# Convolution loads over two DMA queues, residual load after them, in a fused ConvNeXt block and window graph layer

### What is the reference?

```python
def _L0_conv_ref(x, conv_w, conv_b, ln_g, ln_b, w1, b1, w2, b2, layer_scale):   # x: 32x24x56x56 f32
    h = conv_7x7_depthwise(x, conv_w) + conv_b
    h = (h - mean_over_channels) * rsqrt(var_over_channels + eps) * ln_g + ln_b
    h = gelu(h @ w1 + b1)                      # 24 -> 96
    h = (h @ w2 + b2) * layer_scale            # 96 -> 24
    return h + x

def _L1_conv_ref(x, ...):                      # on windows of 8x8 pixels
    y = affine(conv1x1(x, fc1_w, fc1_b), fc1_s, fc1_t)
    idx = top_9_nearest_by_cosine(nodes(y))    # in each window
    feat = concat(x_i, x_j - x_i)              # for the 9 neighbours
    h = max over neighbours of gelu(affine(feat @ ew + eb, es, et))
    return affine(conv1x1(h, fc2_w, fc2_b), fc2_s, fc2_t) + x
```

### What does the change do?

SyncE keeps the first half block, the first params and blocks 1, 3 and 5. ScalarE, as its first instructions, issues the second half block, blocks 2 and 4 and the large part of the params. SyncE waits until block 5 has landed before it issues the residual input.

```diff
             load_channels(0, CB // 2, half_in)
-            load_channels(CB // 2, CB, conv_in[0])
             sp.dma_start(par[:, 0:NFIRST], params[:, 0:NFIRST]).then_inc(s["first_in"], 16)
-            for k in range(1, NCB):
+            for k in range(1, NCB, 2):
                 load_channels(CB * k, CB * k + CB, conv_in[k])
-            sp.dma_start(par[:, NFIRST:NCOL], params[:, NFIRST:NCOL]).then_inc(s["par_in"], 16)
+            sp.wait_ge(conv_in[NCB - 1], 16)
             sp.dma_start(xr[:, :], xres).then_inc(s["xres_in"], 16)
             for n in range(3):
                 pass_idx(n)
@@ -395,6 +394,10 @@
+            act.dma_start(cw[:, CB // 2:CB], conv_in_d[:, CB // 2:CB]).then_inc(conv_in[0], 16)
+            for k in range(2, NCB, 2):
+                act.dma_start(cw[:, CB * k:CB * k + CB], conv_in_d[:, CB * k:CB * k + CB]).then_inc(conv_in[k], 16)
+            act.dma_start(par[:, NFIRST:NCOL], params[:, NFIRST:NCOL]).then_inc(s["par_in"], 16)
             act.wait_ge(s["mhalf_set"], 1)
             nc.scalar.activation(warm[:, :], mhalf[:, 0:1], ACT.Gelu)
             act.wait_ge(s["first_in"], 16)
```

### What did one profiled run look like?

One profiled execution on the slowest core, in us unless ns is written; L12 is line 12 of the kernel. 1 busy time (PEld: TensorE's weight loads), 2 busy tenths in 40 slices (PEclk: granted clock), 3 DMA queues, 4 the chain that ended last, 5 costly groups with the idle time before them and its releaser, 6 DMA issues.

```text
span 230.1 us, 5382 instructions; the slowest of 8 cores (225.0 to 230.1 us)
## 1 busy us (share of the span) xinstructions
PE 197.8 (86%) x2046; PEld 116.3 (51%) x2046; DVE 174.7 (76%) x498; ACT 138.4 (60%) x222; POOL 63.4 (28%) x37
## 2 busy tenths in 40 slices
PE   2398869999897988999989989999899888987982
PEld 2287445446453654555546545555465555554530
DVE  0115967743765699799898997998989999799593
ACT  2490128978615666865666668656666666666560
POOL 9400396795330323053003240530032400000000
PEclk9999979999959999999999999999999999999996
DMA  6999300000132452403343325133433135314621
GB/s 151 254 322 343 146 3 1 3 3 1 35 82 73 131 136 76 108 19 95 91 126 97 100 53 149 30 93 95 132 97 93 49 97 142 90 41 133 39 50 40
DMA packets 18137, 21.97 MB, mean 95 GB/s; under 512 B 12864, under 2 KB 13888, under 8 KB 17984
## 3 DMA queue, kind: packets, MB, share of 16 engines
q1 hardware_dynamic: 18112, 21.63, 35.2%
HBM read 19.82 MB, written 1.81 MB: 94 GB/s over the span
## 4 chain that ended last, share of the span: by engine, by line
PE 69%; ACT 8%; DMA 7%; issue 7%; DVE 5%; SPq 1%; POOL 1%; DVEq 0%; ACTq 0%; POOLq 0%
PE bank L835 28%; PE bank L814 9%; DMA cw<-in_conv 7%; PE bank L752 4%; PE bank L822 4%; ACT pb L370 4%; PE bank L744 4%; PE bank L731 3%; PE bank L678 3%; PE bank L688 3%; PE bank L737 3%; PE bank L695 3%; PE bank L760 2%; DVE cw L559 2%; PE bank L804 2%
## 5 line engine op out<-in xcount | busy, mean ns | idle before, releaser
L835 PE MATMUL bank<-hot,pb 128*64 128x512 bf16 x588 | 73.0, 382 | 0.6 <-issue 0.6
L835 PEld LDWEIGHTS bank<-hot,pb 128*64 128x64 bf16 x588 | 31.9, 109 | 27.4 <-issue 4.3
L550 DVE TENSOR_SCALAR hot<-idxb,par 64x2048 bf16<-64x2048 uint16 (+1 forms) x50 | 39.5, 790 | 2.1 <-DMA idxb<-idx_d 1.3
L271 POOL TENSOR_TENSOR rn<-nv,mhalf 112x16 f32<-112x16 f32 x7 | 22.5, 3211 | 62.0 <-DVE hsq L498 62.0
L559 DVE TENSOR_REDUCE cw<-cv 112x128 f32<-112x1152 f32 (+1 forms) x26 | 33.0, 1301 | 4.7 <-ACT cv L345 4.5
L559 DVE TENSOR_REDUCE cw<-dev 112x128 f32<-112x1152 f32 x24 | 31.5, 1347 | 2.0 <-ACT dev L345 1.9
L394 ACT ACTIVATE cv<-bank 112x1024 f32<-112x1024 f32 (+1 forms) x26 | 25.8, 994 | 11.0 <-PE bank L835 10.8
L814 PE MATMUL bank<-wp,yb 128*64 128x192 f32 x196 | 22.1, 345 | 11.8 <-ACT pb L370 11.8
L394 ACT ACTIVATE dev<-bank 112x1024 f32<-112x1024 f32 x24 | 24.6, 1027 | 11.2 <-PE bank L835 11.0
L362 ACT CAST pb<-bank 128x384 bf16<-128x384 f32 (+1 forms) x25 | 11.8, 474 | 27.8 <-PE bank L814 27.8
L266 POOL TENSOR_TENSOR rs<-ve,mhalf 128x14 f32<-128x14 f32 x7 | 18.7, 2682 | 22.6 <-DVE ve L468 22.6
(11 more groups left out here) (73 smaller groups left out, 264.9 us busy)
## 6 DMA issues: line engine op xcount, KB each, us to landing
idxb<-idx_d SPq DMA_DIRECT2D x48, 256.0 KB, 4.0
cw<-in_conv SPq DMA_DIRECT2D x5, 704.0 KB, 14.2
xr<-in_xres SPq DMA_DIRECT2D x1, 1568.0 KB, 21.4
out<-x SPq DMA_DIRECT2D x7, 224.0 KB, 4.1
par<-in_params SPq DMA_DIRECT2D x1, 913.0 KB, 18.0
cw<-in_conv SPq DMA_DIRECT2D x2, 352.0 KB, 4.5
idx_d<-idx SPq DMA_DIRECT2D x24, 8.0 KB, 1.4
idxb<-idx_d SPq DMA_DIRECT2D x2, 128.0 KB, 6.3
```

What stands on the lines that cost most here:

```text
L271: nc.gpsimd.tensor_tensor(rn[:, :], nv[:, :], mhalf[0:KP, :], ALU.pow).then_inc(s["rn_done"], 1)
L550: nc.vector.tensor_scalar(hot[rows, h, k, :, 0:V].rearrange(pattern), idxb[rows, k, :, 0:V].rearrange(pattern), P("row_j")[rows], None, AL ...
L835: last = mm(bank[NN * i:NN * i + NN, EB + 2 * q + v, :], pb[:, kp, part, v, 2 * q + i, :], hot[:, i, k, :, v, q, :], start=part == 0, stop ...
```

### What were the times without the change?

| what | value |
|---|---|
| time, median of 3 runs | 231.04 us (230.74 to 233.09) |
| profiled execution, own time | 232.15 us |
| its span, slowest core (core 1) | 230.1 us |
| spans of the 8 cores | 225.0 to 230.1 us |
| mean granted TensorE clock, 8 cores | 0.969 to 0.987 |
| PE busy | 197.8 us (86%) |
| VectorE busy | 174.7 us (76%) |
| ScalarE busy | 138.4 us (60%) |
| GpSimd busy | 63.4 us (28%) |
| DMA moved | 21.97 MB, mean 95 GB/s |

### Did it help?

The kernel now needs 2.2% more time.

The changed kernel took 236.05 us (median, 235.66 to 237.66) against 231.45 us for the kernel before; the ratio is 1.0217 with a 95% interval of 1.0139 to 1.0295, so it is slower, by about 2%. (Medians here are over all executions, while the ratios leave out those in which one half of the chip or the whole execution was clearly slower than its like, so a ratio can differ a little from the quotient of two medians.)

What follows compares the result with a forecast made beforehand. The prediction took the kernel's start to be bound by loads, until the last four channels land at 21.3 us. Its terms, 2.5 - 1.3 = +1.2 us passed on whole, gave 232.2 us, range 228.8 to 235.0.

Steps and rivals of the forecast that it cites:

- I take back 1.3 us: Early load stretch, 198 and 292 GB/s: two queues may interleave packets better, gaining 1.3 us, half of what full 337 GB/s brings.
- about 2.5 us: Loads at kernel start: 0.83 MB more moved by the last channels' landing, engines already busy at 337 GB/s, costs about 2.5 us.
- follows: Kernel start: convolution, layer norm and all TensorE work follow the last four channels' landing at 21.3 us; bytes ahead count.
- passed on whole, since TensorE follows almost without gaps: From the last landing to the kernel's end: the net +1.2 us on the path reaches the total time undiminished.
- the slow way: Last channels: even share, no rate gain, longer TensorE idling with lower clock, 234 to 235 us; slower by over 1%: 0.32.
- The residual off the path: Residual load after the convolution's last landing needs some 4.8 us; VectorE asks some 10 us after that landing, so no cost.

### Why was the prediction wrong?

**The direction.** A slowdown was forecast, 232.2 us with a range of 228.8 to 235.0; the measured time is 236.05 us against 231.45 us, so the loss is 4.6 us where 1.2 us was forecast, and the time lies above the range.

**Main cause.** Splitting the convolution's loads over two queues moved no more bytes per second (5.22 MB by 20 us instead of 5.15 MB), but changed what lands when. Two things follow. First, the blocks no longer land in the order in which TensorE takes them: block 2 landed at 11.6 us and block 1 only at 14.5 us, where with one queue block 1 came at 10.6 us and the others after it in turn. TensorE waits for block 1, and then five blocks of the convolution follow nearly in a row, 9 to 11 us of work. Second, the 913 KB of params share the engines with block 5, which lands about 1.8 us later (22.3 us against 20.5 us). The first normalised strip starts 1.9 us later. With the params put behind block 5 on SyncE's queue, the rest of the change left in, block 5 landed at 19.5 us, but the strip came only 0.9 us earlier (0.3 us in a second kernel with the same loads), since TensorE was still busy with the earlier blocks; that kernel took 1.015 times the time before (1.006 to 1.023). With only the residual's wait added to the kernel before, the factor was 1.003 (0.999 to 1.007). So the split of the convolution's loads costs about 1.5% by itself. Putting the params ahead of block 5 on a single queue made the kernel slower by 2.0% (1.0 to 3.0%) with no second queue at all.

**The step "I take back 1.3 us" for a better rate in the early stretch** failed. The rate of the first three stretches of 4 us was 145, 196 and 299 GB/s in the mean of the cores before and 130, 213 and 309 GB/s after. The engines' busy share was already 0.96 and 0.98 from 4 to 12 us, and a second queue gave the same engines nothing to raise the rate with. The Trainium skill has a rule for this in "Trainium Kernel Development and Optimization", section Key Constraints: DMAs from SyncE, ScalarE and GpSimd run on the same 16 engines and interleave, and issuing from several only saves issue time. The trace agrees, with 5.22 and 5.15 MB by 20 us. The term was also miscounted: half of what 337 GB/s would bring over 198 and 292 GB/s in those 8 us is 1.1 us, not 1.3 us.

**The step "about 2.5 us" for 0.83 MB more ahead of the last landing** was near in size, and by luck. The landing moved by 1.8 us. But the bytes were not counted rightly: when block 5 landed before, 5.2 MB had moved already in the mean of the cores, and not the 4.44 MB of the blocks and first params, so loads issued behind a block were under way before it was complete. With the change it was 5.4 MB, hardly more; the landing came late with the engines running dry, at a mean busy share of 0.91 from 16 to 20 us (1.01 before) and 0.38 on the slowest core from 20 to 22 us. Why the last pieces of block 5 come so late with two queues isn't shown.

**The step that everything "follows" the landing of the last four channels** failed. It counted only the bytes and not the order of the earlier blocks. With one queue most blocks were computed while the next ones landed; with two, TensorE waited 4.0 to 6.4 us for block 1, the last 2.9 us of it (mean) with block 2 there, and was then, on five of the 8 cores, without a wait until the end. After that wait it needed 2.9 us for block 1 and 2.0 to 2.6 us for block 2, against 1.35 us for the last ones. The kernel before pays that slow pace too (2.9 us for block 1 on its slowest core), but while later blocks are still landing. That is why an earlier last landing, with the params moved, brought so little: on that kernel's slowest core block 5 landed at 19.2 us and would be done at 20.8 us if computed at once, but the five blocks ended at 23.2 us. By an estimate, at 1.35 us per block from block 3's landing at 17.3 us on, they would have ended at 21.6 us; so the slow pace is the larger part of that delay, and the order of landing the smaller. No run changed the pace or the order alone.

**The step "passed on whole, since TensorE follows almost without gaps"** failed for the slowest core, which sets the time. Over all executions on record the mean core loses 2.9 us and the slowest 4.0 us; in the profiled ones it is 2.5 and 5.5 us. With the change the params are there before the convolution ends, so the idle-filling matmuls run at once and are over 2.5 us before the first strip, on all 8 cores; before, TensorE waited for the params (0.8 us on the slowest core, up to 2.2 us on another) or ran those matmuls at the lower clock, which left a shorter gap. After the 2.5 us of idling every core shows a stretch at 1.2 GHz in the MLP's first strip. Four more filling matmuls removed it on all 8 cores, in two kernels, and brought the first residual 1.2 us closer to the first strip (10.4 instead of 11.7 us). How much of that is the change's own loss isn't shown: before, it was 11.4 us, with 3.4 to 10.2 us at the lower clock on seven of the 8 cores between 20.6 and 35 us. A lower clock was named in the prediction only as a side of the slow way, at 234 to 235 us, and at the last channels, not ahead of the first turn.

**The residual off the path** was right: with only its wait added, the kernel took 1.003 times the time before (0.999 to 1.007).

**What stays open.** What makes the slowest core lose over 1 us more than the mean one isn't known. Between 60 and 80 us some cores show a second stretch at the lower clock, 13.7 us long on the changed kernel's slowest core and 6.8 us before. It is seen on 8 of 16 profiled cores in the two kernels with the 2.5 us gap (with and without the params put back), and on 1 of 16 in the two with the gap filled. But the kernel before has it on 3 of 8 cores, as many as the changed one, and the one with each block split over both queues on 6 of 8, three of them with gaps of at most 0.7 us. So the early gap doesn't explain it alone. And with the params put back and the gap filled, 1.1% (0.7 to 1.5%) is still lost, more than the 0.7 us that the first residual was late in the one execution profiled.

### What carries over to other kernels?

If the DMA engines are already busy, expect a second queue to reorder what lands rather than to move more: what matters is how long each consumer waits for its own piece, so loads that are used one after another should arrive one after another, and what isn't needed yet should stand behind them, not beside them. When loads are dealt out to two queues in turn, look up in which order they land: here the second block came 2.9 us ahead of the first, and nobody could use it. Judge a change of loads by when each block starts on its engine, not by the last landing alone. And where a kernel fills idle time to keep TensorE's clock, check after every change of timing that the filling still reaches the next real matmul.

### What did the runs show of the hardware?

- A load of 128 partitions split into two of 64, one per queue, moved 4.67 MB by 20 us where the whole loads moved 5.15 MB, with the engines' busy share at 1.0 from 8 to 20 us in both. The two queues did not keep step: on the slowest core the halves on ScalarE's queue landed 11.4 us after their issue, those on SyncE's 15.7 us (medians of five), though both were issued between 2 and 7 us.
- Idling for 2.54 us ahead of the first turn was followed by the lower clock on all 16 profiled cores of the two kernels where it was about that long on nearly every core (2.0 us at the least); with the gap at 0.2 us or less none of 16 fell there. Shorter gaps left it open: of ten cores of three other kernels with gaps of 1.7 to 2.1 us, five fell and five didn't.
- With more bytes in flight from the start, the first half of block 0 came later: TensorE began at 5.2 to 7.9 us instead of 4.0 to 4.5 us.
- After waiting 4.0 to 6.4 us for a load, TensorE needed 2.9 us for 32 matmuls of 112x98 in f32 that took 1.35 us each block once it was running, though the granted clock in the rows reads 1.00 there.
- On one queue, 5.2 MB had moved when the last of 4.44 MB landed: later loads were moving before an earlier one was complete.
- Two queues that share the engines need not advance evenly: SyncE's first load of 704 KB stood behind 352 and 108 KB and landed at 14.5 us, ScalarE's behind 352 KB at 11.6 us. That the 108 KB, which landed at 9.2 us, held SyncE's queue up isn't shown.
